# A product over the whole array ahead of each head's scores in the last attention

### What is the reference?

```python
def _L1_xattn_ref(q, k, v, Wq, bq, Wk, bk, Wv, bv, Wo, bo):
    ...
    qh = (q @ Wq + bq).reshape(B, LQ, HEADS, D_K).transpose(0, 2, 1, 3)
    kh = (k @ Wk + bk).reshape(B, LKV, HEADS, D_K).transpose(0, 2, 1, 3)
    vh = (v @ Wv + bv).reshape(B, LKV, HEADS, D_K).transpose(0, 2, 1, 3)
    scale = 1.0 / np.sqrt(D_K)
    scores = jnp.einsum('bhqd,bhkd->bhqk', qh, kh) * scale
    attn = jax.nn.softmax(scores, axis=-1)
    out = jnp.einsum('bhqk,bhkd->bhqd', attn, vh)
    concat = out.transpose(0, 2, 1, 3).reshape(B, LQ, D_MODEL)
    return concat @ Wo + bo
```

### Which lines change?

A product of `pair_of16` (128 x 128, bf16, stationary) with `first_of16`, read four times over as 512 columns, is put ahead of both pairs of score products of each head of the last attention, after the waits for their bank. Both tables already lie on chip, for the masks of the causal attention. The product fills the whole bank, and the scores then overwrite it (`start=True`).

```diff
+                def fill_array(bank):
+
+                    mm(bank.rearrange("p t q -> p (t q)"), pair_of16[:, :],
+                       first_of16[:, :].unsqueeze(1).to_broadcast([P, 4, P]), start=True, stop=True)
+
                 def head_products(n):
...
                         r, c = slice(HD * k, HD * k + 3 * HD0), U_ % 4
                         q, kk = LQ[s % 2][r, c, :], LK[s % 2][r, c, :]
+                        fill_array(SC[0][:, n % 2, :, :])
                     for t in range(TT):
                         last = mm(SC[0][:, n % 2, t, :], q[:, t * P:(t + 1) * P], kk, start=True, stop=True)
...
                         r, c = slice(HD * k, HD * k + 3 * HD0 + 1), U_ % 4
                         q, kk = LQ[s % 2][r, c, :], LK[s % 2][r, c, :]
+                        fill_array(SC[1][:, n % 2, :, :])
                     for t in range(TT):
                         last = mm(SC[1][:, n % 2, t, :], kk[:, t * P:(t + 1) * P], q, start=True, stop=True)
```

### What did one profiled run look like?

The page is one execution under the profiler, slowest core; times in us unless marked ns, Lnnn a source line. Parts: engine busy times, 40 slices in busy tenths (PEclk is TensorE's granted clock), DMA queues, the critical chain, the costliest instruction groups (busy, mean ns, idle before and its releaser), DMA issues.

```text
span 862.8 us, 16223 instructions
## 1 busy us (share of the span) xinstructions
PE 754.9 (87%) x5792; PEld 554.9 (64%) x5792; DVE 507.0 (59%) x1353; ACT 426.4 (49%) x1071; POOL 287.8 (33%) x400
## 2 busy tenths in 40 slices
PE   3455799789989899899999989989888999999987
PEld 2233456567666576599888977757565454767666
DVE  2467757588687687454543446445445676674642
ACT  1111347565656566664544458555553464554311
POOL 0111246356455466520000016323231463444200
PEclk9675889899999999899999999999999585999988
DMA  7214056354262656100000000000000500000000
GB/s 230 81 33 114 20 132 154 86 124 93 61 149 54 170 123 181 46 1 2 1 1 1 1 1 2 2 1 1 1 2 15 182 2 2 2 2 8 7 8 6
DMA packets 20494, 45.31 MB, mean 53 GB/s; under 512 B 5720, under 2 KB 9384, under 8 KB 20416
## 3 DMA queue, kind: packets, MB, share of 16 engines
q1 hardware_dynamic: 18688, 40.83, 18.8%
q10 hardware_dynamic: 1728, 3.45, 1.1%
HBM read 17.89 MB, written 0.52 MB: 21 GB/s over the span
## 4 chain that ended last, share of the span: by engine, by line
PE 63%; DVE 15%; issue 9%; ACT 7%; DMA 3%; POOL 2%; SPq 1%; POOLq 0%; DVEq 0%; ACTq 0%
PE G L501 9%; PE SC L748 7%; PE SC L735 7%; PE SC L680 6%; PE G L506 4%; PE SO L720 3%; PE G L543 3%; PE SC L770 3%; ACT causal_probs L1064 3%; PE G L847 3%; PE SC L656 3%; DVE shift_cols L1443 2%; PE SO L802 2%; DMA stacked_q<-shift_rows 2%; PE SM L697 2%
## 5 line engine op out<-in xcount | busy, mean ns | idle before, releaser
L1079 ACT ACTIVATE exps<-SC 128x512 f32<-128x512 f32 x192 | 114.3, 597 | 116.4 <-PE SC L680 115.6
L1443 DVE TENSOR_REDUCE shift_cols<-SC 128x2 f32<-128x512 f32 x192 | 129.7, 684 | 45.9 <-PE SC L656 45.1
L1522 POOL TENSOR_TENSOR rstd<-variance,consts 128x2 f32<-128x2 f32 x52 | 37.9, 730 | 311.3 <-DVE variance L1139 308.0
L1591 POOL TENSOR_TENSOR VB<-exps 128x256 f32<-128x256 f32 x128 | 95.1, 750 | 71.3 <-ACT exps L1079 70.5
L1053 ACT ACTIVATE hidden<-SC,cols 128x256 f32<-128x256 f32 x128 | 53.6, 471 | 66.5 <-PE SC L735 66.3
L1606 POOL TENSOR_TENSOR causal_probs<-causal_probs,inverse 128x256 f32<-128x256 f32 x64 | 51.6, 828 | 84.1 <-DVE inverse L1456 84.1
L680 PE MATMUL SC<-stacked_q,stacked_k 100*128 100x256 f32 x256 | 66.5, 343 | 10.4 <-DMA stacked_q<-shift_rows 8.8
L1064 ACT ACTIVATE causal_probs<-SC,negmax 128x128 f32<-128x128 f32 (+1 forms) x128 | 52.3, 423 | 42.8 <-DVE negmax L1451 42.8
L1477 DVE SCALAR_TENSOR_TENSOR R<-SC,small,R 128x128 f32<-128x128 f32 x128 | 39.0, 346 | 55.8 <-PE SC L748 55.2
L748 PEld LDWEIGHTS SC<-ffn_w,hidden 128*128 128x128 f32 x512 | 66.0, 192 | 5.3 <-issue 1.8
L735 PE MATMUL SC<-XN,ffn_w 128*128 128x256 f32 x256 | 67.7, 389 | 0.0
(11 more groups left out here) (262 smaller groups left out, 1572.4 us busy)
## 6 DMA issues: line engine op xcount, KB each, us to landing
stacked_k<-k_hi SPq DMA_DIRECT2D x64, 128.0 KB, 2.4
stacked_q<-q_hi SPq DMA_DIRECT2D x64, 128.0 KB, 2.4
ffn_w<-in_ffn_w SPq DMA_DIRECT2D x16, 512.0 KB, 4.5
stacked_k<-k_lo SPq DMA_DIRECT2D x32, 128.0 KB, 2.4
stacked_q<-q_lo SPq DMA_DIRECT2D x32, 128.0 KB, 2.5
rows<-in_rows ACTq DMA_DIRECT2D x1, 840.0 KB, 8.0
a_weights<-in_a_li ACTq DMA_DIRECT2D x3, 256.0 KB, 8.4
w_a_li<-in_a_li SPq DMA_DIRECT2D x3, 256.0 KB, 4.1
```

The lines of the kernel that those rows point to most:

```text
L1079: fn(exps[:, n % EXPS, :, :].rearrange("p t q -> p (t q)"), SC[1][:, n % 2, :, :].rearrange("p t q -> p (t q)"), ACT.Exp, scale=ATTENTIONS ...
L1443: v.tensor_reduce(shift_cols[:, n // UNIT % 4, :, n % UNIT], SC[0][:, n % 2, :, :], axis=AX.X, op=ALU.max, negate=True).then_inc(head_max, 1)
L1591: v.tensor_tensor(kept[n % EXPS].rearrange("p t q -> p (t q)"), exps[:, n % EXPS, 0, :], exps[:, n % EXPS, 1, :], ALU.add).then_inc(kept_r ...
```

### How fast was the old version?

| | |
|---|---|
| time, median of 3 runs | 867.23 us (856.26 to 869.15) |
| profiled execution, its own time | 864.75 us |
| its span | 862.8 us |
| mean granted TensorE clock | 0.91 |
| TensorE busy, products (PE) | 754.9 us, 87% |
| VectorE busy (DVE) | 507.0 us, 59% |
| ScalarE busy (ACT) | 426.4 us, 49% |
| GpSimd busy (POOL) | 287.8 us, 33% |
| chain of work that ended last, share of TensorE | 63% |

### What was expected?

The prediction took TensorE to bound the last attention's stage; 867 us plus 40 us of added work (27 for columns, 13 for lost overlap) minus 18 us from the clock gave 889 us, range 862 to 920 us.

### Did it help?

The kernel now needs 9.5% more time.

The changed kernel takes 945.1 us (median of 10 runs, 932.2 to 968.4); before, 864.3 us (median of 10). The ratio is 1.095, with a 95% interval of 1.088 to 1.102. A median is over all executions, while a ratio compares only the fast ones of both kernels (some executions of any kernel here are slower by over 1.5%), so it need not be the quotient of two medians.

The account below looks back on a forecast made before the run.

Parts of the forecast that it names:

- The step that TensorE bounds the stage of the last attention's heads: From 670 to 803 us TensorE is busy 129.9 of 133 us, so added work lands almost whole on the path.
- The term for the 128 products' columns, 27 us: In the last attention, 128 added products of 512 columns at an estimated 0.21 us each add 27 us at full clock.
- The term for the lost overlap, 13 us: Two heads' scores can no longer run side by side in the last attention: 0.2 us on each of 64 heads.
- The term for the clock, 18 us back: At 670 to 694 and 715 to 735 us, the half clock mostly returns to full: 18 of 22 us back.
- The case in which the clock stays low, 922 us: Clock stays low in the last attention's stage: 867 + 40 + about 15 = 922 us.
- The strongest way to the other side, 852 us: Added products lie under the scores' weight loads, costing 10 us; the clock gives back 22 us and a little more.

### Why was the prediction wrong?

**The main cause.** The added product ahead of the scores for the maxima stands in TensorE's queue between the score products of two heads. These use 24 and 25 of the 128 rows, on different rows, and had run side by side. (Below, the transposed scores of one head and, right behind them, the scores for the maxima of another, with the products added to them, are a slot.) With a product over all rows between them they run one after the other, and the clock stays low for longer. Shown by order: with both added products moved ahead, so that the two heads' scores follow each other directly, the kernel takes 870.0 us in place of 945.1 us, with the same 128 products, and the ratio to the kernel before is 1.011 in place of 1.095. Most of these 75 us come by way of the clock. Over all executions compared, the work counted at full clock (span times mean clock) fell from 839 to 815 us, and the time lost to the clock from 103 to 52 us. Shown by each half alone too: the product between costs 53 us (920.5 beside 867.5 us), the one ahead of both heads' scores 11 us (878.2 us).

**The step that TensorE bounds the stage of the last attention's heads: right.** It was busy 129.9 of 133 us there before the change, and the added work did land in the time.

**The term for the 128 products' columns, 27 us: right in kind.** 512 columns take 0.22 us by the durations (379 ns against 216 ns for 128 columns). With both products ahead of adjacent scores a slot takes 0.98 us in place of 0.44 us, and the part behind 650 us, where the last attention runs, grows by 30 us, counted at full clock.

**The term for the lost overlap, 13 us: the step that was mis-sized.** I put 0.2 us on each of 64 heads, without a row for it. The traces show 0.43 us for one head's two score products alone, at full clock, the same as for two heads' together; so the loss is the whole 0.43 us, 27 us over 64 heads, and it is 0.72 us at half clock (710.17 to 710.89). On top come some 0.1 us for each turn between score products and a product over all rows, which the sum had at nothing: an added product of only 16 columns still holds the queue 0.11 us. The Trainium skill, "TensorEngine Tiling (Array Packing)", section "Key Properties", says that "Changing tiling mode (not just tile) drains the TensorE". The 0.11 us fit such a drain, but do not show it: the load of the added product's weights takes 0.10 us in the same place. In sum a slot went from 0.44 to 1.50 us at full clock (twice 0.43 us for the scores, twice 0.22 us for the columns, twice 0.1 us for the turns), and the part behind 650 us, counted at full clock, grew by 60 us (180 to 240 us) where I had summed 40 us.

**The term for the clock, 18 us back: the step that failed.** I took it that the added products would fill the array well enough to bring back the 2.4 GHz. Among the heads of the last attention, where I had 44 us at half clock nearly gone, there were about 80 us in the profiled execution. In the whole part behind 650 us the time at half clock rose from 64 to 85 us, which costs about 10 us. That execution had a better clock than most: over all executions compared, 103 us were lost to the clock in place of 74 to 80 us before. So the clock took 23 to 29 us where I had 18 us back. With the work above, 55 to 60 us where I had 40, that covers the miss of 56 us and the whole loss of 81 us. The runs show when the clock does come back: behind 650 us, with the same products and the scores side by side it was 4 us at half clock, with one product ahead of adjacent scores 26 us, with one product between them 116 us, and with 16-column products between them 173 us. So the columns do help the clock, but scores in single file take more of it than the columns give: with one product between them 101 us were lost to the clock over the executions, with one ahead of them 71 us. The arrangement that loses the overlap lengthens the queue and slows the clock under it. Dense tables in place of the nearly empty mask tables left the loss as it was (942.2 us).

**The case in which the clock stays low, 922 us: the nearest, and still 23 us short.** Its condition is what happened, but it was built on 40 us of added work where 55 to 60 us came, and its about 15 us for the clock were 23 to 29 us.

**The strongest way to the other side, 852 us: wrong for this change.** It had the added columns hidden under the weight loads of the scores. That nearly happens where the added product uses only the head's own 32 rows: a slot grows by just 0.12 us, and the kernel takes 866.0 us, ratio 0.998 (0.990 to 1.006). It does not happen for a product over all rows. Even where the clock was fully back, with both products ahead of adjacent scores, the columns cost at least what it gave: 870.0 us, ratio 1.011 (1.005 to 1.016).

**What stays open.** Why exactly the clock stayed at 1.2 GHz for 59 us with TensorE busy throughout. The runs order it by how the products stand, not by a mechanism. One profiled execution each stands behind the us at half clock; that one product between the scores has 116 us there and both products 85 us need not be a difference of the arrangements, as over the executions compared 101 and 103 us are lost to the clock. Open too is whether the 0.1 us of a turn is a drain or a weight load that nothing hides.

### What carries over to other kernels?

Before an instruction is put into TensorE's queue, look in the timeline for products on few rows whose starts lie within 0.01 us of each other: a product over all rows that comes between them costs their overlap beside its own time. A product meant to raise the clock belongs ahead of such a group, or on the rows of its neighbours, though neither made this kernel faster. And a busy share of 100% does not tell whether that time is one product at a time or two at once. A gain at the clock is to be weighed against the columns spent on it: here a clock of 0.99 was bought for at least what it brought.

### What did the runs show of the hardware?

- Two score products of 256 columns on 24 rows take 0.43 us alone, and four on two groups of rows take 0.44 us. The Trainium skill, "TensorE: Matmul & The Clock Gate", section "Why this matters for your kernels", states that small products on distinct row groups run concurrently; the trace agrees, with starts 0.01 us apart.
- A product over all rows between such groups holds the queue 0.11 us with 16 columns, and 0.32 us with 512. A second one right behind it adds 0.22 us.
- TensorE was busy 59.00 of 59 us at a granted clock of 0.50. A busy engine by the profile is not enough for 2.4 GHz.
- Taking 31/32 of the columns out of the added products left the time where it was (943.9 beside 945.1 us): over the executions compared, the work counted at full clock fell from 839 to 807 us, and the time lost to the clock rose from 103 to 136 us.
